# First cross attention: the order of its start, its copies and its fallback mean

### What does this kernel compute?

```python
def _L0_xattn_ref(query, key_value, Wq, bq, Wk, bk, Wv, bv, Wo, bo):
    NUM_HEADS = 16
    CLAMP = 10000.0
    ...
    q = (query @ Wq + bq).reshape(B, Nq, H, D).transpose(0, 2, 1, 3)
    k = (key_value @ Wk + bk).reshape(B, Nkv, H, D).transpose(0, 2, 1, 3)
    v = (key_value @ Wv + bv).reshape(B, Nkv, H, D).transpose(0, 2, 1, 3)
    attn = jnp.einsum('bhqd,bhkd->bhqk', q, k) * scale
    attn = jnp.clip(attn, -CLAMP, CLAMP)
    attn = jax.nn.softmax(attn, axis=-1)
    attn = jnp.where(jnp.any(jnp.isnan(attn)), jnp.asarray(1.0 / Nkv, attn.dtype), attn)
    x = jnp.einsum('bhqk,bhkd->bqhd', attn, v).reshape(B, Nq, Cq)
    return x @ Wo + bo

x = x + _L0_xattn_ref(_layernorm(x, axis=-1), ctx_768, ...)
```

### What does the change do?

1. At the start PE transposes the normalised tokens `xn` ahead of the keys of batch 0, and ACT copies them out ahead of the keys.
2. The block-diagonal queries `qd`, made before by two DVE operations for all batches, are made by four, one for each batch, straight from PSUM with a scaled mask; the first scores wait for the first only. This holds for both cross attentions.
3. ACT sums the context over its 512 columns for each batch (four passes with an accumulator), POOL spreads the means, and one product with `wv0` gives the mean of the values, where before 32 products with a uniform matrix, a copy and a transpose did.
4. That mean and the check for not-a-number go to bank 1; the values of batch 3 go to bank 0 in place of bank 7, and the transposes of `inverse` for batches 1 and 2 no longer wait for later values.
5. In the first cross attention ACT copies the transposed group 13 too, ahead of its last two Exp, and copies group 1 ahead of the keys of batch 3; DVE checks the not-a-number sums ahead of its copies in round 8.
6. Fewer `fill`: 3 for 8 after the queries (both layers), none ahead of the scores of pairs 2 and 3, none in round 8 of the first layer, but 8 of them into bank 3 for 8 into bank 1 ahead of its last product. The four products of batch 2's first rounds stand together.

```diff
@@ -57,7 +57,7 @@
-EARLY = [("ident", 128), ("wk0", 128), ("wq0", 128), ("bq0", 1), ("own4", 4),
+EARLY = [("ident", 128), ("wk0", 128), ("wq0", 128), ("bq0", 1), ("own4", 4), ("own4_scaled", 4),
          ("wv0", 128), ("wo0", 128), ("head32", 32), ("ones", 128)]
 LATE = [("causal_add", 32), ("causal_mul", 32), ("rope_cos", 128), ("rope_sin", 128), ("cum", 128),
@@ -166,12 +166,12 @@
         probs = sb("probs", [128, 2, SK])
         probsT = sb("probsT", [128, 2, SK])
-        qT = sb("qT", [128, T])
+        ctx_mean = sb("ctx_mean", [128, T])
         negmax = sb("negmax", [128, NG])
         nan_sum = sb("nan_sum", [128, NG])
         nan_hit = sb("nan_hit", [128, NG])
         nan_any = sb("nan_any", [128, 1])
-        uniform = sb("uniform", [128, S])
+        ctx_sum = sb("ctx_sum", [128, B])
         den = sb("den", [128, NG])
         rden = sb("rden", [128, NG])
...
@@ -330,16 +328,16 @@
         PAIRS = NG // 2
-        TURNED_BY_ACT = (1, 3, 5, 7, 9, 11, 15)
+        TURNED_BY_ACT = ((1, 3, 5, 7, 9, 11, 13, 15), (1, 3, 5, 7, 9, 11, 15))
         def turned_count(layer, i):
-            by_act = i in TURNED_BY_ACT
-            of_layer = len(TURNED_BY_ACT) if by_act else NG - len(TURNED_BY_ACT)
-            return of_layer * layer + sum((j in TURNED_BY_ACT) == by_act for j in range(i + 1))
+            by_act = i in TURNED_BY_ACT[layer]
+            ahead = sum((j in TURNED_BY_ACT[0]) == by_act for j in range(NG)) if layer else 0
+            return ahead + sum((j in TURNED_BY_ACT[layer]) == by_act for j in range(i + 1))
         PV_BANK = (6, 6, 6, 0)
         L0_KEYS = {-1: ((0, 4),), 0: ((1, 5), (2, 6)), 1: ((3, 7),)}
-        L0_VALUES = {1: (0, 6), 2: (1, 7), 4: (2, 7), 6: (3, 7)}
+        L0_VALUES = {1: (0, 6), 2: (1, 7), 4: (2, 7), 6: (3, 0)}
         scored_pair = [psum[:, 1024 * k:1024 * k + 1024] for k in range(2)]
         qd = big_a[:, 0:512]
@@ -410,7 +408,6 @@
             n = Steps(pool, pool_set)
             n.done(pool.memset(ctxT[DC:CA, :], 1.0))
-            n.done(pool.memset(uniform[:, :], 1.0 / SK))
             n.done(pool.memset(minus_half[:, :], -0.5))
             n.done(pool.memset(grp8[:, :], -1.0))
@@ -420,6 +417,9 @@
             rstd(1)
+            pool.wait_ge(ctx_summed, B)
+            n.done(pool.tensor_scalar(ctx_mean[0:CA, :].rearrange("p (b q) -> p b q", b=B),
+                                      ctx_sum[0:CA, :].unsqueeze(2).to_broadcast([CA, B, S]), 1.0 / SK, None, ALU.mult))
             pool.wait_ge(load["early_rest"], 16)
             for b in range(B):
@@ -487,7 +487,7 @@
-        SET_T, SET_C, SET_G, SET_U, SET_L3 = 1, 2, 4, 5, 9
+        SET_T, SET_G, SET_M, SET_U, SET_L3 = 1, 3, 4, 5, 9
@@ -508,6 +508,21 @@
             def context_attention(layer):
                 g0 = NG * layer
+
+                def sum_context(b):
+
+                    if b:
+                        act.wait_ge(ctx_summed, b)
+                    act.activation(act_a[0:CA, 0:SK], ctxT[:, b * SK:(b + 1) * SK], ACT.Copy,
+                                   accum_out=ctx_sum[0:CA, b:b + 1]).then_inc(ctx_summed, 1)
+
+                def turned(j):
+
+                    act.wait_ge(probsT_in_psum, g0 + j + 1)
+                    if j % 4 == 1 and j >= 2 * HG:
+                        act.wait_ge(pc_in_psum, B * layer + j // HG - 1)
+                    act.copy(probs_turned(layer, j), banks[5][:, :]).then_inc(turned_act, 1)
+
                 for p in range(PAIRS + 3):
                     if p >= 4 and p % 2 == 0:
@@ -518,10 +533,19 @@
                         if layer == 0:
                             if p == 0:
+                                act.wait_ge(load["ctxT_first"], 16)
+                                act.wait_ge(pool_set, SET_T)
+                                sum_context(0)
+                                context_keys(0, *L0_KEYS[-1][0])
+                                act.wait_ge(load["ctxT_rest"], 16)
+                                sum_context(1)
+                                sum_context(2)
                                 context_keys(0, *L0_KEYS[0][0])
                             act.wait_ge(clip_ready, p + 1)
                             act.activation(scored_pair[p % 2], scored_pair[p % 2], ACT.Tanh, accum_out=nan_sum[:, p:p + 1]).then_inc(guard_read, 1)
+                            if p == PAIRS - 1:
+                                turned(2 * p - 1)
                         if layer == 0:
                             act.wait_ge(negmax_ready, p + 1)
@@ -533,14 +557,12 @@
                             act.activation(probs[:, k, :], src, ACT.Exp, bias=negmax[:, i:i + 1],
                                            accum_out=den[:, i:i + 1]).then_inc(probs_ready, 1)
+                    if 1 <= p <= PAIRS and 2 * p - 1 in TURNED_BY_ACT[layer] and not (layer == 0 and p == PAIRS - 1):
+                        turned(2 * p - 1)
                     if layer == 0 and p < 2:
                         context_keys(0, *L0_KEYS[p][-1])
-                    if 1 <= p <= PAIRS and 2 * p - 1 in TURNED_BY_ACT:
-                        j = 2 * p - 1
-                        act.wait_ge(probsT_in_psum, g0 + j + 1)
-                        if j % 4 == 1 and j >= 2 * HG:
-                            act.wait_ge(pc_in_psum, B * layer + j // HG - 1)
-                        act.copy(probs_turned(layer, j), banks[5][:, :]).then_inc(turned_act, 1)
+                    if layer == 0 and p == 2:
+                        sum_context(3)
             def pair_weights(n):
@@ -707,7 +729,6 @@
             ACT0, DV0, PE0 = CAU_ACT + 2 * B, CAU_DVE + 2 * B, CAU_PE + B + 1
-            context_keys(0, *L0_KEYS[-1][0])
             turn_norm(0)
             context_attention(0)
@@ -769,17 +790,19 @@
                     pe.wait_ge(weights_ready, 4)
                 pe.matmul(banks[2][:, 0:T], wq, xnT[:, :], start=True, stop=True).then_inc(q_in_psum, 1)
-                fill(8, 6)
+                fill(3, 6)
                 def scores(p):
                     b = p // 2
+                    if p < 2:
+                        pe.wait_ge(qbd_ready, B * layer + (B if p else 1))
                     if p % 2 == 0:
-                        pe.wait_ge(qbd_ready, layer + 1)
                         pe.wait_ge(keys_ready, B * layer + b + 1)
                     if p >= 2:
                         if layer == 0:
                             pe.wait_ge(guard_read, p - 1)
-                            fill(4, 2 * (p % 2))
+                            if p >= 4:
+                                fill(4, 2 * (p % 2))
                         else:
                             pe.wait_ge(probs_ready, g0 + 2 * p - 2)
@@ -791,7 +814,7 @@
                 def copied(i):
-                    pe.wait_ge(turned_act if i in TURNED_BY_ACT else turned_dve, turned_count(layer, i))
+                    pe.wait_ge(turned_act if i in TURNED_BY_ACT[layer] else turned_dve, turned_count(layer, i))
                 def turn_probs(i):
@@ -819,24 +842,19 @@
                         ins.then_inc(pc_in_psum, 1)
-                def uniform_values(c):
-
-                    if c == 0:
-                        pe.wait_ge(v_ready, 4)
-                        pe.wait_ge(pool_set, SET_C)
-                    for b in range(B):
-                        k = b * CK + c
-                        ins = pe.matmul(banks[7][b * S:(b + 1) * S, 0:D], uniform[:, :], big_c[:, k * D:(k + 1) * D],
-                                        start=c == 0, stop=c == CK - 1, skip_group_check=True)
-                    if c == CK - 1:
-                        ins.then_inc(mean_in_psum, 1)
+                def mean_and_guard():
+
+                    pe.wait_ge(pool_set, SET_M)
+                    pe.matmul(banks[1][:, 128:256], w("wv0", CA), ctx_mean[0:CA, :], start=True, stop=True)
+                    pe.wait_ge(nan_ready, 1)
+                    pe.matmul(banks[1][:, 256:256 + PAIRS], w("ones"), nan_hit[:, 0:PAIRS], start=True, stop=True).then_inc(nan_in_psum, 1)
                 def turn_inverse(b):
...
                     if b:
                         pe.wait_ge(inverse_out, B * layer + b)
-                    if layer == 0 and b < 3:
+                    if layer == 0 and b < 2:
                         pe.wait_ge(v_ready, b + 2)
@@ -844,7 +862,7 @@
                     if p == 0:
                         scores(0)
-                    if p == PAIRS:
+                    if layer == 1 and p == PAIRS:
                         fill(8, 1)
                     if 1 <= p <= PAIRS:
@@ -870,29 +888,29 @@
                     if 3 <= p < PAIRS + 3:
                         b, half = (p - 3) // 2, (p - 3) % 2
-                        if p < PAIRS + 1:
+                        early = layer == 0 and b == 2
+                        if early and half == 0:
+                            for c in range(CK):
+                                weighted(b, c)
+                        elif p < PAIRS + 1 and not early:
                             weighted(b, 2 * half)
```

(57 more changed lines are left out.)

### What did one profiled run look like?

One profiled execution on the slowest core, in us unless ns is written; L12 is line 12 of the kernel. 1 busy time (PEld: TensorE's weight loads), 2 busy tenths in 40 slices (PEclk: granted clock), 3 DMA queues, 4 the chain that ended last, 5 costly groups with the idle time before them and its releaser, 6 DMA issues.

```text
span 284.3 us, 5700 instructions
## 1 busy us (share of the span) xinstructions
PE 259.4 (91%) x2227; PEld 206.8 (73%) x2227; DVE 177.5 (62%) x475; ACT 120.6 (42%) x309; POOL 47.5 (17%) x52
## 2 busy tenths in 40 slices
PE   8889979878889999899889999999899889988996
PEld 7356757647864668688767767888699468877996
DVE  1679974585648983958757966533486443453774
ACT  2488861146578754453135545504222132511220
POOL 4000200000003800000050191030000258000000
PEclk9999997999999999999999999999999997999999
DMA  6599999000000000000290000056000600000000
GB/s 166 186 419 431 405 424 387 16 0 0 2 0 0 3 3 2 0 0 2 47 385 14 2 0 0 3 178 267 0 1 2 258 3 0 2 0 0 2 1 12
DMA packets 4047, 25.78 MB, mean 91 GB/s; under 512 B 498, under 2 KB 1138, under 8 KB 2356
## 3 DMA queue, kind: packets, MB, share of 16 engines
q1 hardware_dynamic: 4020, 25.41, 22.9%
HBM read 25.34 MB, written 0.07 MB: 89 GB/s over the span
## 4 chain that ended last, share of the span: by engine, by line
PE 72%; DVE 14%; ACT 8%; issue 5%; POOL 1%; POOLq 0%; DVEq 0%; ACTq 0%
PE psum L1029 10%; PE psum L1042 7%; PE psum L788 5%; PE psum L934 5%; PE psum L803 5%; PE psum L957 4%; PE psum L816 3%; PE psum L744 3%; PE psum L948 2%; PE psum L1257 2%; PE psum L755 2%; PE psum L739 2%; PE psum L1310 2%; PE psum L1176 2%; PE psum L761 2%
## 5 line engine op out<-in xcount | busy, mean ns | idle before, releaser
L420 POOL TENSOR_TENSOR nw<-nw,minus_half 128x1 f32<-128x1 f32 x13 | 7.2, 553 | 135.4 <-DVE nw L1347 104.3
L604 ACT ACTIVATE probsT<-psum 128x256 f32<-128x256 f32 (+2 forms) x24 | 11.8, 490 | 29.1 <-PE psum L1029 29.0
L744 PE MATMUL psum<-early 128*128 128x128 f32 x172 | 23.3, 276 | 0.0
L1620 DVE SCALAR_TENSOR_TENSOR act_a<-probsT,psum 128x256 f32<-128x256 f32 (+2 forms) x24 | 13.3, 553 | 13.4 <-ACT probsT L604 12.9
L744 PEld LDWEIGHTS psum<-early 128*128 128x128 f32 x172 | 19.6, 142 | 2.2 <-issue 2.0
L803 PE MATMUL psum<-early,probs 128*128 128x128 f32 x128 | 19.0, 286 | 1.8 <-ACT kv L543 0.8
L1029 PE MATMUL psum<-xnT,f_w 128*128 128x128 f32 x160 | 20.2, 277 | 0.2 <-DVE big_a L1629 0.2
L803 PEld LDWEIGHTS psum<-early,probs 128*128 128x128 f32 x128 | 14.8, 146 | 6.7 <-ACT probs L534 3.8
L1042 PE MATMUL psum<-f_w,big_a 128*128 128x128 f32 x128 | 18.0, 279 | 1.7 <-DVE x L1637 1.5
L1029 PEld LDWEIGHTS psum<-xnT,f_w 128*128 128x128 f32 x160 | 18.9, 192 | 0.4 <-DVE big_a L1629 0.4
L572 ACT ACTIVATE probs<-psum,negmax 128x512 f32<-128x512 f32 x16 | 11.0, 689 | 17.7 <-DVE negmax L1486 16.4
(11 more groups left out here) (374 smaller groups left out, 568.1 us busy)
## 6 DMA issues: line engine op xcount, KB each, us to landing
f_w<-in_f_w SPq DMA_DIRECT2D x3, 1024.0 KB, 18.0
late<-in_late SPq DMA_DIRECT2D x1, 2952.5 KB, 12.8
f_w<-in_f_w SPq DMA_DIRECT2D x1, 2048.0 KB, 21.9
f_w<-in_f_wg SPq DMA_DIRECT2D x1, 2048.0 KB, 8.8
f_w<-in_f_wd SPq DMA_DIRECT2D x2, 1024.0 KB, 8.0
f_wg<-in_f_wg SPq DMA_DIRECT2D x1, 1536.0 KB, 28.2
f_wu<-in_f_wu SPq DMA_DIRECT2D x1, 1536.0 KB, 27.5
f_wd<-in_f_wd SPq DMA_DIRECT2D x1, 1536.0 KB, 29.2
```

What stands on the lines that cost most here:

```text
L604: act.activation(tg[:, e % 2, 0:C], banks[e % 2][:, 0:C], ACT.Tanh, scale=0.5).then_inc(tanh_ready, 1)
L744: pe.transpose(banks[bank][:, 0:T], ident, ident)
L1620: gated_at[e] = st.count(v.scalar_tensor_tensor(out=act_a[:, 0:C], in0=tg[:, e % 2, 0:C], scalar=1.0, in1=banks[e % 2][:, 0:C], op0=ALU.ad ...
```

### How fast was the old version?

| | before |
|---|---|
| time, median of 3 runs | 285.7 us (284.49 to 287.68) |
| the profiled execution's own time | 286.18 us |
| its span, first to last instruction | 284.3 us |
| mean granted TensorE clock | 0.988 |
| busy share of PE, DVE, ACT, POOL | 91%, 62%, 42%, 17% |
| chain that ended last: PE, DVE, ACT, issue | 72%, 14%, 8%, 5% |
| clock in the stretch 40 to 46 us | 0.72 |
| first cross attention, to its addition to x | 0 to 50.67 us |
| PE, DVE and ACT busy from 16 to 32 us | 15.18, 13.64 and 12.73 us |

### What was predicted before the run?

The first cross attention, whose result every later sublayer waits for, was taken to set the time: 3.9 + 0.6 + 0.3 + 0.6 = 5.4 us, 285.7 - 5.4 = 280.3 us, range 277.8 to 283.2.

### Did it help?

The kernel now needs 3.2% less time.

| | before | after |
|---|---|---|
| time, median | 286.17 us (284.49 to 287.68, 4 runs) | 276.71 us (276.39 to 278.02, 4 runs) |
| ratio after / before | | 0.9679, 95% interval 0.9615 to 0.9744 |
| span of the profiled execution | 284.3 us | 274.9 us |
| mean granted clock in it | 0.988 | 1.0 |
| first cross attention, to its addition to x | 50.67 us | 42.94 us |

A forecast was written before the change was run, and what follows sets the result against it.

The forecast's parts named there:

- the largest term: End of the first cross attention, last Exp to the addition to x: 10.2 us would become 6.3, 3.9 us saved.
- the start: Start of the first cross attention: first scores about 1.4 us earlier, ACT giving most back, 0.6 us counted.
- the middle: Pairs of the first cross attention: copying group 1 earlier frees PE, the fourth context sum costs about as much, 0.3 us net.
- the tail: First cross attention, last Exp to addition: without the wait, fill and products of the mean 6.3 us, so 3.9 saved.
- The second cross attention would start 0.6 us sooner: Second cross attention: its scores would start sooner by some 0.6 us.
- The way to slower: First cross attention: ACT passes four sums to every pair and the clock falls with less fill, 287 us; slower by over 1% 0.03.

### Why was the prediction wrong?

It forecast 280.3 us with a range of 277.8 to 283.2; the kernel took 276.71 us. The direction and the largest term were right, the sizes were not: 5.4 us were forecast and 9.5 came. The steps that failed are the start and the middle of the first cross attention, where the new work on ACT was charged by its length and the dropped filler on PE at nothing, and the tail, where the filler that the change takes away was left in the price.

**The main cause of the gain** is the tail of the first cross attention: from the last Exp to the addition 10.21 us before and 5.24 after, 4.97 of the 9.4 us by which the span shrank. With PE's wait for the copy of the last values, the eight fill behind it, DVE's extra copy and the old mean of the values put back, the stretch took 8.16 us at the full clock and the kernel 280.85 us, so 2.92 us are shown to be this order of work; with the wait, fill and extra copy alone it was 1.98 us, with the old mean alone 1.19 us. The other 2.05 us were there in the kernel before only: its last eight transposes took 1.91 us where they take 1.04 at the full clock, with a granted clock of 0.61 from 41.3 to 45 us. About 1.4 to 1.5 us of them are read as the clock and 0.6 as the later place of sixteen instructions of batch 2; no run isolates that, nor shows whether that place brought the fall.

How much of the whole gain is the clock can be read a second way. The kernel before was launched fourteen more times beside the experiments. Its two launches with a mean clock of 1.0 had spans of 282.2 and 282.3 us, its eight at 0.988 spans of 284.3 to 284.9; the changed kernel's three at 1.0 had 274.6 to 275.0. So some 7.4 us of the gain are the order of the work and some 2 us the clock.

Point by point:

- **The tail would go from 10.2 to 6.3 us.** The causes named were right. The size was off because it was borrowed from the second cross attention, whose 5.9 us still hold eight fill ahead of its last transposes: they start 1.35 us behind its last Exp there, and 0.14 us in the changed first one. To that I added 0.4 us for the predicated copy and the inverse on POOL; 0.23 us of it show, as the changed kernel needs 3.74 us from the end of the last transposes to the addition in the first cross attention and 3.51 in the second. Measured: 5.24 us.
- **The first scores would start 1.4 us sooner, and ACT would give back most of it, leaving 0.6 us.** The first half is right: 7.62 us, 9.08 before. The second is not. The sums were charged 0.9 us apiece on top of the load, and the copy of the next keys was put at 10.7 us; it came at 10.02. The two sums took 0.76 us apiece with the read of the accumulator and ran from 8.63 to 10.1 us, while PE was still projecting the keys that ACT was to copy next (to 9.80 us), in a place where ACT had stood idle for 4.01 us before. They held the first Tanh back by 0.16 us at most: it came 2.86 us behind the first scores, and 2.70 in the two kernels without the sums. The first Tanh gained 1.31 us, or 1.55 us counted from the end of PE's opening products, which took 0.24 us longer in the changed kernel's profile. With the old start put back the first Tanh came 1.21 us later and so did the addition.
- **The middle would gain 0.3 us, the fourth sum eating most of the reordered copy.** This step missed most: 1.46 us. I left out the eight fill that the change drops ahead of the scores of pairs 2 and 3, 0.87 us on the path, and gave the fourth sum its full length. With the copy order put back alone the stretch was 0.57 us longer, with copy order and fill put back it was 25.78 us again (25.80 before). The fourth sum did put the Tanh of the pair behind it 0.63 us later, but the one after that only 0.03 us; all four sums together cost 0.16 us between the first and the last Tanh.
- **The second cross attention would start 0.6 us sooner.** Right: 0.74 us, and 0.73 us with the old queries and their eight fill put back.
- **The eleventh sublayer was not in the sum.** It took 20.40 us before and 19.44 after, though nothing in it was changed. The difference is the clock at its start, 0.58 from 236 to 240 us before and 1.00 in the changed kernel. It cannot be called an effect of any one part: all six experiments keep nearly all of the change, and each profile of them shows the fall at the same place in the program, with 20.2 to 21.4 us for the sublayer. Of the changed kernel's four runs three lie at 276.4 to 276.8 us and one, with a mean clock of 0.993, at 278.02. Why the fall mostly stays away there is left open; that it did is luck for the changed kernel's time.
- **The way to slower** (ACT passes its sums on to every pair, and the clock falls with less fill) did not come: the sums cost 0.16 us over the eight pairs, and the granted clock was 1.00 through the whole first cross attention, with 21 fewer fill in it.

The terms as forecast and as measured: tail 3.9 and 4.97, start 0.6 and 1.31, middle 0.3 and 1.46, second cross attention 0.6 and 0.74, eleventh sublayer 0 and 0.96, together 5.4 and 9.4 us.

### What carries over to other kernels?

An engine that runs in order pays for a wait at the place where it stands: a transpose that stood behind an unrelated copy was worth, with the filler behind it and one copy on DVE, 1.98 us here, and the sixteen products (32 instructions), the copy and the transpose that the change removed 1.19 us. Work added to an engine costs only what does not fit into a wait it already has: four sums of 0.76 us on ACT cost at most 0.32 us together. So look up what that engine waits for at that very place before charging it by its length. And filler work that keeps an engine warm is on the path as soon as its input is there. When a tail is priced by a similar one elsewhere, first take out of the other what the change takes out of this one.

### What did the hardware show?

A mean clock over a launch hides where it fell: 0.988 over the whole launch stood for 0.61 in one stretch of 3.7 us and 0.58 in one of 4 us, worth about 1.5 and 0.96 us. The eleventh sublayer, first in the changed kernel and then in the one with copy order and fill of the middle put back, where its code is the same:

```profile
228.00:232.00 4.00, 3.32 (x26) 2.79 (x26) 1.60 (x7) 0.96 (x5) 2.96 (x5) 1.00 0.00 0
```

```profile
229.00:233.00 4.00, 3.62 (x20) 3.26 (x18) 1.27 (x5) 0.54 (x3) 2.95 (x6) 0.62 0.00 0
```

PE did 26 instructions in 3.32 us in the one and 20 in 3.62 us in the other. The same fall did not come with every wait: with the wait, fill and mean of the old tail put back PE stood idle for 1.52 us ahead of its fill and kept its clock, in the kernel before it stood for 1.97 us and lost it. And it came without a long one: in the kernel before PE was never idle for more than 0.39 us at a stretch from 228.9 to 236.9 us, and between 236 and 237 the clock fell the second time. Read in steps of 1 us the granted clock of the kernel before is 0.54, 0.50 and 0.50 from 42 to 45 us, and 0.50 three times from 237 to 240. The Trainium skill, "TensorE: Matmul & The Clock Gate", section "What's actually happening", says that the gate knows two levels only, set by how busy TensorE has lately been, and that the moment of the change differs between runs. By that, 0.61 is a stretch mostly at 1.2 GHz with the rest at 2.4; the trace agrees, with its steps at 0.50 and with eight transposes that took 1.91 us against 1.04 at the full clock, and no run here shows what exactly decides.

The mean clock of a run has to be read with care. In the kernel before it goes with the time: spans of 282.2 and 282.3 us at 1.0, 283.0 to 283.6 at 0.993 and 0.994, 284.3 to 284.9 at 0.988 and 285.6 at 0.986. But with the old mean put back, two runs printed 0.994 and 1.0 and had spans of 276.3 us each. The Trainium skill, "TensorE: Matmul & The Clock Gate", section "Seeing it yourself", warns that the clock's trace events have been seen to be unreliable; these two runs agree with the warning.

The opening is a source of scatter: the same 24 instructions of PE that open each kernel took 4.49 to 5.49 us, with a granted clock printed as 1.00 from 2.92 to 5.92 us, although PE did 6 instructions in the first of these microseconds and 7 to 10 in the last. ACT's first copy started between 5.69 and 6.79 us in kernels with the same start, and the first Tanh of the changed start with its sums between 10.21 and 11.16 us. Effects under about 1 us in the first sublayer can only be read as distances between its own rows.
